# Layer one's feed-forward and layer two in one block of instructions

### What is the reference?

```python
x = x + tanh(g_xattn[0]) * differential_attention(layernorm(x), ctx, ctx, ...)
# routed and shared feed-forward of layer one
xf = layernorm(x)
shared = silu(xf @ shared_w1.T) * (xf @ shared_w2.T) @ shared_w3.T
scores = sigmoid(xf @ router_w.T)
_, top_idx = top_k(scores + expert_bias, 2)
gates = scores * one_hot(top_idx, 8).sum(axis=-2)
h1, h2 = split(einsum('td,ehd->teh', xf, w12), 2, axis=-1)
routed = einsum('teh,edh->td', silu(h1) * h2 * gates[:, :, None], w3)
x = x + tanh(g_ffn[0]) * (shared + routed)
# layer two
qh, kh, vh = heads(layernorm(x) @ W_q.T), heads(ctx @ W_k.T), heads(ctx @ W_v.T)
attn = softmax(where(mask == 0, -1e9, qh @ kh.T / sqrt(16)))
x = x + tanh(g_xattn[1]) * ((attn @ vh) @ W_o.T)
h = gelu(layernorm(x) @ w1[e] + b1[e])
x = x + tanh(g_ffn[1]) * (h @ w2[e] + b2[e])
```

### What was edited?

The blocks of layer one's feed-forward and of layer two become one. Units 0 to 12 now precede the experts (`AT` is 13), and three units follow. During the experts' loop the queues also load layer two's weights, mask, first context, b1 and b2, and ScalarE and VectorE split the four projection weights. After the experts, TensorE runs the last three units interleaved with the first batch's K, V, turned x and Q. GpSimd fetches the answers in order of batch: tiles 0 to 3 during the last units, with their combines there, and tiles 4 to 15 after them; VectorE combines these at every second head from head 2 on. The first dense weights are loaded after the last combine and split during batch 2 (it was batch 1), the second's are loaded from batch 4 (it was 3). The on-chip memory is laid out anew; the PSUM banks are shared; the dense feed-forward's hidden tile has three pairs of columns where it had four, and `back` lies over `each_down`. The diff is shown without white space changes and without the memory declarations.

```diff
...
     SHARED = FF // UH
-    AHEAD = 3
-    AT, TOTAL = AHEAD * NG, SHARED * NG
+    TOTAL = SHARED * NG
+    AT = TOTAL - NG + 1
     SLOT_TILES = 2 * B * S // P + E - 1
...
             sp.dma_start(rows[:, i % RING], slots[i * P:(i + 1) * P, :]).then_inc(rows_loaded[i % RING], 16)
+            beside(sp, i)
-        @block.gpsimd
-        def _(pool):
+    def gpsimd(pool):
         nc.gpsimd.memset(zeros[:], 0.0).then_inc(filled, 1)
...
         split(3)
-            stored(pool, SLOT_TILES)
-            for t in range(NT):
+        def fetch(t):
             wait(pool, both_added, t - FETCH + 1)
...
-            def up(v):
+        def up(v, parts_of_f=range(UC)):
             u, n = divmod(v, NG)
             k = u % 2
-                for f in range(UC):
+            for f in parts_of_f:
                 q = UC * v + f
...
         pe.wait_ge(chain, NAMED)
-            pe.wait_ge(w_split, 3)
         pe.wait_ge(each_loaded, 16 * 2 * E)
...
         pe.wait_ge(y_ready, SLOT_TILES)
-            for v in range(AT, TOTAL):
-                if v % NG == 0:
-                    pe.wait_ge(w_split, v // NG + 1)
-                up(v)
-                if v > AT:
-                    down(v - 1)
-            down(TOTAL - 1)
+        return up, down
-        @block.scalar
-        def _(act):
+    def scalar(act, beside):
         act.wait_ge(small, 32)
...
                 act.dma_start(answers[n * P:(n + 1) * P, :], y[:, n % RING]).then_inc(y_stored[n % RING], 16)
-            for v in range(AT, TOTAL):
-                unit(v, v == AT)
-            upper_half(TOTAL - 1, 1)
+            beside(act, i)
+        return gated, upper_half
-        @block.vector
-        def _(dve):
+    def vector(dve, beside):
         def moments(lot):
...
-            def combine(t, added):
+        def combine(t):
             r = t % FETCH
             dve.wait_ge(fetched[r], 32 * (t // FETCH + 1))
-                dve.wait_ge(x_added, added)
+            dve.wait_ge(x_added, TOTAL - NG + t // TILES + 1)
             row = X[:, t, :]
...
                     .then_inc(hT_ready, 1)
-            for v in range(AT, TOTAL):
-                unit(v, v == AT)
-                if v > AT:
-                    wait(dve, both_added, EARLY[v - AT - 1])
-                    add(v - 1)
-                    for t in range(EARLY[v - AT - 1], EARLY[v - AT]):
-                        combine(t, v)
-            lower_half(TOTAL - 1, 1)
-            wait(dve, both_added, EARLY[-1])
-            add(TOTAL - 1)
-            for t in range(EARLY[-1], NT):
-                combine(t, TOTAL)
+            beside(dve, i)
+        return mix, lower_half, add, combine
+    banks = (psH, psD, psM)
+    done = {"e_up": e_up, "affinity_turned": affinity_turned, "x_added": x_added, "both_added": both_added, "stored": stored,
+            "tiles": SLOT_TILES, "at": AT, "total": TOTAL, "group": TILES}
+    return {"sync": sync, "gpsimd": gpsimd, "tensor": tensor, "scalar": scalar, "vector": vector, "banks": banks,
+            "done": done}
+def second_layer(nc, A, mem, ctx, ffn):
-def second_layer(nc, A, mem):
...
     raw2 = [w[:, 1].rearrange("p (f n) -> p f n", f=FC) for w in (own_raw, later_raw)]
-        psS = [ps(f"scores{a}") for a in range(2)]
-        psT = [ps(f"turned{a}") for a in range(2)]
-        psO, psM = ps("summed"), ps("spare")
-        psK, psQ = ps("first_k"), ps("first_q")
-        psY = [psT, [psK, psQ]]
+    (psS, psT), (psO, psD), (psM, psN) = ffn["banks"]
+    psY = [psT, [psD, psN]]
...
     SPARE += [("f", e, None) for e in range(2, E)]
-        OPENING = [("K", 0, psK), ("xT", 0, psM), ("Q", 0, psQ), ("V", 0, psO)]
+    OPENING = [("K", 0, psM), ("V", 0, psN), ("xT", 0, psM), ("Q", 0, psN)]
     ORDER = [(n, k) for n, k, _ in OPENING + SPARE]
...
+    def half_pair(g):
+        return slice(g % 3 * 2, g % 3 * 2 + 2)
     def tasks(u):
...
-        def f32(ap):
-            return ap.bitcast(F32)
+    def load_w(sp, n):
+        sp.dma_start(raw_w[:, WEIGHTS.index(n)], A[f"L1_w{n}"].rearrange("(c p) n -> p c n", p=P)).then_inc(loaded[n], 16)
-        block = ctx.enter_context(nc.Block())
+    def load_ctx(sp, b):
+        wait(sp, ctx_split, b)
+        sp.dma_start(raw_c[:], ctx_v[b]).then_inc(loaded["ctx"], 16)
-        @block.sync
-        def _(sp):
-            def load_w(n):
-                sp.dma_start(raw_w[:, WEIGHTS.index(n)], A[f"L1_w{n}"].rearrange("(c p) n -> p c n", p=P))\
-                    .then_inc(loaded[n], 16)
+    def sync_beside(sp, i):
-            load_w("k")
-            load_w("v")
-            sp.dma_start(raw_m[:], A["mask_keys"].rearrange("(t q) k -> q t k", q=P)).then_inc(loaded["mask"], 16)
-            load_w("o")
+        if i in (4, 5, 6, 8):
+            load_w(sp, WEIGHTS[(4, 5, 6, 8).index(i)])
+        if i == 7:
+            load_ctx(sp, 0)
+        if i == 9:
+            sp.dma_start(raw_m, A["mask_keys"].rearrange("(t q) k -> q t k", q=P)).then_inc(loaded["mask"], 16)
+        if i == 10:
             sp.dma_start(b1_rows[:], A["L1_ffn_b1"].rearrange("e (f p) -> (e f) p", p=P)).then_inc(loaded["b1"], 16)
+        if i == 28:
+            sp.wait_ge(w_split, 4)
+            sp.dma_start(b2, A["L1_ffn_b2"].partition_broadcast(P)).then_inc(loaded["b2"], 16)
+    def sync(sp):
         def stack(name, b):
...
-            def load_ctx(b):
-                sp.wait_ge(ctx_split, b)
-                sp.dma_start(raw_c[:], ctx_v[b]).then_inc(loaded["ctx"], 16)
         def load_expert(e):
...
+        load_ctx(sp, 1)
         stack("K", 0)
         stack("Q", 0)
-            load_ctx(1)
-            sp.wait_ge(w_split, 4)
-            sp.dma_start(b2, A["L1_ffn_b2"].partition_broadcast(P)).then_inc(loaded["b2"], 16)
-            load_expert(0)
         for b in range(B):
...
             if b + 2 < B:
-                    load_ctx(b + 2)
-                if b == 3:
+                load_ctx(sp, b + 2)
+            if b == 1:
+                sp.wait_ge(done["both_added"], NT)
+                load_expert(0)
+            if b == 4:
                 wait_piece(sp, 0, 7)
...
-            split_ctx(0)
-            root(0)
+        pool.wait_ge(done["affinity_turned"], 1)
         nc.gpsimd.memset(V[:, :, :, :, DH:DH + 1], 1.0)
         nc.gpsimd.memset(V[:, :, :, :, DH + 1:32], 0.0).then_inc(padded, 1)
-            root(1)
-            split_ctx(1)
         pool.wait_ge(loaded["b2"], 16)
         nc.gpsimd.tensor_scalar(b2, b2, gates[:, 3:4], None, ALU.mult).then_inc(b2_scaled, 1)
-            pool.wait_ge(raw_loaded[0], 32)
+        pool.wait_ge(done["e_up"], done["tiles"])
+        split_ctx(0)
+        done["stored"](pool, done["tiles"])
+        for n in range(ST + 1):
+            fetch(n)
+        root(0)
+        split_ctx(1)
+        fetch(ST + 1)
+        root(1)
+        for n in range(2 * ST, NT):
+            fetch(n)
         for u in range(UNITS):
             b, i = divmod(u, H)
-                if b == 1 and i % 2 == 1:
+            if b == 2 and i % 2 == 1:
+                if i == 1:
+                    pool.wait_ge(raw_loaded[0], 32)
                 upper(0, i // 2)
...
             wait(pe, group_done, g)
+            if g == 0:
+                pe.wait_ge(done["x_added"], done["total"])
             for k in range(ST):
...
                     for t in range(2):
-                            f = 2 * p + t
-                            last = nc.tensor.matmul(psY[e % 2][q][:, 0:D], hidden[:, a, f, q * P:(q + 1) * P], W2[e % 2][:, b, f],
+                        last = nc.tensor.matmul(psY[e % 2][q][:, 0:D], hidden[:, a, g % 3 * 2 + t, q * P:(q + 1) * P],
+                                                W2[e % 2][:, b, 2 * p + t],
                                                 start=(p == 0 and n == 0 and t == 0),
...
-            pe.wait_ge(mem["ident_ready"], 1)
-            for name, k, bank in OPENING:
+        def first(n):
+            name, k, bank = OPENING[n]
             if name in ("Q", "K", "V"):
...
             task(name, k, bank)
+        one, two, three = range(done["at"], done["total"])
+        first(0)
+        shared_up(one)
+        first(1)
+        shared_up(two)
+        shared_down(one)
+        wait_empty(pe, "K", 0)
+        first(2)
+        shared_up(three, (0,))
+        wait_empty(pe, "V", 0)
+        first(3)
+        shared_up(three, (1,))
+        shared_down(two)
+        wait_empty(pe, "xT", 0)
         pe.wait_ge(loaded["b1"], 16)
-            nc.tensor.transpose(psT[1][:, 0:E * FC], b1_rows[:], ident[0:E * FC, 0:E * FC]).then_inc(b1_turned, 1)
+        nc.tensor.transpose(psM[:, 0:E * FC], b1_rows[:], ident[0:E * FC, 0:E * FC]).then_inc(b1_turned, 1)
+        shared_down(three)
         scores(0)
...
-        @block.scalar
-        def _(act):
-            act.dma_start(raw_c[:], ctx_v[0]).then_inc(loaded["ctx"], 16)
-            act.dma_start(raw_w[:, 1], A["L1_wq"].rearrange("(c p) n -> p c n", p=P)).then_inc(loaded["q"], 16)
```

(159 more changed lines are left out.)

2066 lines of the change are left out of this document (1010 added, 1056 removed).

### What did one profiled run look like?

The page is one execution under the profiler, slowest core; times in us unless marked ns, Lnnn a source line. Parts: engine busy times, 40 slices in busy tenths (PEclk is TensorE's granted clock), DMA queues, the critical chain, the costliest instruction groups (busy, mean ns, idle before and its releaser), DMA issues. The chain is left out here.

```text
span 1068.4 us, 21439 instructions
## 1 busy us (share of the span) xinstructions
PE 926.4 (87%) x6695; PEld 729.5 (68%) x6695; DVE 740.1 (69%) x2630; ACT 650.3 (61%) x1879; POOL 479.2 (45%) x716
## 2 busy tenths in 40 slices
PE   4598998999998738999899999735999999999997
PEld 4477777777775526788666667634776767769987
DVE  3699999999998645565422223654878777786775
ACT  2598988998998514322233332114777777787874
POOL 2277787777767543047400003722521111017994
PEclk9599999999999859999999999867999999999999
DMA  9889979988987049102122222349434633405550
GB/s 214 210 192 172 208 172 190 183 201 182 173 200 159 1 154 348 45 26 104 60 74 90 89 70 79 99 107 210 70 59 57 146 60 55 60 2 168 178 178 30
DMA packets 106094, 135.53 MB, mean 127 GB/s; under 512 B 10176, under 2 KB 79744, under 8 KB 105856
## 3 DMA queue, kind: packets, MB, share of 16 engines
q1 hardware_dynamic: 96208, 119.35, 48.7%
q0 software_dynamic: 3072, 8.39, 2.4%
q10 hardware_dynamic: 6704, 6.43, 1.7%
HBM read 79.87 MB, written 16.52 MB: 90 GB/s over the span
## 5 line engine op out<-in xcount | busy, mean ns | idle before, releaser
L410 ACT ACTIVATE d_Z<-d_Z,d_negmax 128x256 f32<-128x256 f32 x512 | 253.4, 498 | 31.1 <-DVE d_negmax L497 30.2
L497 DVE CUSTOM_DVE_ANT_0 d_Z<-d_scores,d_bias 128x256 f32<-128x256 f32 x512 | 191.0, 410 | 0.0
L237 POOL TENSOR_SCALAR d_second<-d_Z,d_coef,minus_lambda 128x256 f32<-128x256 f32 x256 | 141.2, 561 | 35.0 <-PE d_turned L324 23.9
L322 PE MATMUL d_turned<-ident,d_Z 128*128 128x128 f32 x512 | 129.1, 291 | 1.6 <-POOL d_second L237 1.6
L1686 ACT ACTIVATE p_Z<-p_Z,p_negmax 128x256 f32<-128x256 f32 x256 | 114.7, 500 | 14.9 <-DVE p_negmax L1829 13.9
L324 PE MATMUL d_turned<-ident,d_second 128*128 128x128 f32 x512 | 122.3, 278 | 0.0
L1829 DVE CUSTOM_DVE_ANT_0 p_Z<-p_scores,p_bias 128x256 f32<-128x256 f32 x256 | 97.0, 417 | 21.5 <-PE p_scores L1510 21.5
L764 PE MATMUL r_up<-r_xT,r_Wup 128*128 128x512 f32 x384 | 93.7, 401 | 5.8 <-POOL r_Wdown L681 5.2
L714 POOL DMA_INDIRECT r_each_up<-r_answers,r_spot_i x32 | 33.0, 1031 | 143.6 <-issue 143.3
L410 ACT ACTIVATION_READ_ACCUMULATOR d_Z<-d_Z,d_negmax 128x1 f32 x512 | 96.7, 189 | 0.0
L312 PE MATMUL d_scores<-d_k_st,d_q_st 48*128 48x256 f32 x512 | 65.9, 337 | 33.2 <-DVE d_negmax L497 27.0
(11 more groups left out here) (262 smaller groups left out, 2065.0 us busy)
## 6 DMA issues: line engine op xcount, KB each, us to landing
d_bias<-in_mask_full SPq DMA_DIRECT2D x64, 512.0 KB, 6.7
d_k_st<-d_k_src SPq DMA_DIRECT2D x96, 128.0 KB, 5.7
d_q_st<-d_q_src SPq DMA_DIRECT2D x96, 128.0 KB, 6.6
p_wide<-p_source SPq DMA_DIRECT2D x96, 128.0 KB, 4.6
p_own_raw<-in_L_ffn_w SPq DMA_DIRECT2D x10, 1024.0 KB, 8.3
p_PT<-in_L_ffn_w SPq DMA_DIRECT2D x6, 1024.0 KB, 6.5
r_slots<-r_zeros SPq DMA_DIRECT2D x1, 4992.0 KB, 18.6
r_rows<-r_slots SPq DMA_DIRECT2D x39, 128.0 KB, 2.0
```

The costliest lines, as they stand in the source:

```text
L237: last = nc.gpsimd.tensor_scalar(second[:, v % 2, q, :], Z[:, v % 4, 1, q, :], coef[:, v % 4, q:q + 1], mem["minus_lambda"][:, v % H:v % H ...
L322: nc.tensor.matmul(out, Z[:, u % 4, 0, q, k * P:(k + 1) * P], ident[:], is_transpose=True, start=True, stop=False)
L410: last = nc.scalar.activation(Z[:, u % 4, m, q, :], Z[:, u % 4, m, q, :], ACT.Exp, bias=negmax[:, u % 4, m, q:q + 1], scale=-1.0, accum_ou ...
L497: nc.vector.tensor_tensor_reduce(Z[:, u % 4, m, q, :], psS[u % 2][m][:, q * S:(q + 1) * S], bias[:, u % MASKS, q, :], -1.0, FLT_MAX, ALU.a ...
```

### How fast was the old version?

| | before |
|---|---|
| time, median of 3 (lowest to highest) | 1069.69 us (1069.43 to 1073.84) |
| the profiled execution: its time, its span | 1070.14 us, 1068.4 us |
| TensorE matmul, busy | 926.4 us (87%) |
| VectorE, busy | 740.1 us (69%) |
| ScalarE, busy | 650.3 us (61%) |
| GpSimd, busy | 479.2 us (45%) |
| granted clock, mean | 0.948 of full speed |
| feed-forward block of layer one, from the first r_ row to the last combine | 386 to 703 us |
| layer two, to the end | 703 to 1068 us |

### What was expected?

No engine was taken as full between experts and heads, and TensorE as bounding the later stages. 46 us less, minus 10 added ahead and 6 given back, nets 30: 1069.7 to 1040 us, range 1030 to 1053.

### Did it help?

Faster: a run takes 2.3% less time than it did.

The changed kernel takes 1045.71 us (median of 4, 1042.57 to 1049.28) against 1070.99 before (median of 4); the ratio is 0.9765, 95% interval 0.9738 to 0.9792. The profiled execution is the slowest of the four (1049.28 us, span 1047.5), so the gain between the two profiles is 20.9 us where the medians give 25.

What follows compares the result with a forecast made beforehand.

Steps and rivals of the forecast that it cites:

- Nothing is full between the experts and the heads, and 46 us go there: Experts' end to first turned head: no engine full, 41.5 us in place of 87.5, so 46 us less.
- VectorE starts on scores 38 us after the experts: After the experts: three units, projections and the last add, then VectorE's first score about 38 us after the experts.
- Unit 12 ahead of the experts costs 8.5, its weights being split in time, and the work beside the experts 1.5: Before the experts: unit 12, weights split by 520.4, adds 8.5 us; loads and small splits beside them may add 1.5.
- the 10 foreseen: Up to the experts' end: 10 us added by unit 12 and the loads and splits beside the experts.
- The combines give back 6 us in the early heads: Early heads: twelve combines bring 11.5 us of VectorE work; 6 us of the gain allowed as lost, including waits.
- The sum gave 3: Early heads: VectorE at 1.73 us per head against 1.6 loses 3 us, before allowing for waits in its order.
- VectorE as a limit for all 24 heads: Early heads: with 0.48 us more per head, VectorE at 1.73 us becomes the limit for 24 heads.
- The rest keeps its length: Remaining attention and dense feed-forwards: bounded by TensorE, they keep their lengths and merely start earlier.
- The way to the other side, a lower clock through the heads: Attention's 205 us: TensorE's clock falls to 0.8, costing over 40 us, ending near 1083; chance of slower 0.03.
- the forecast 30: Whole kernel: net gain of 30 us, 36 gained between experts and heads less 6 given back.

Runs made afterwards that it cites:

- the six variants: The changed kernel with combines before the heads, projections late, whole opening late (fetches prompt or not), combines of 8 columns, or an add moved ahead; 1043.13 to 1068.50 us.

### Why was the prediction right, with three terms off?

The main cause of the gain: the stretch from the end of the experts to the first head's score on VectorE fell from 78.5 to 43.3 us. In the kernel before it was a chain: the answers' combines ended 51.6 us after the experts, and only then did layer two load, split, project and stack, for 26.8 us up to the first score. In the changed kernel that opening runs beside the experts and the last units, and twelve of the sixteen tiles' answers are fetched and combined during the heads; the last fetch ends at 727.9, 22 us behind the first score. Unit 12, one of the four units that followed the experts, now stands ahead of them and is paid for there with 8.3 us.

Both steps matter, but the runs don't price them cleanly. With the twelve combines put back ahead of the heads the kernel took 1066.1 us, 20.4 more than the changed kernel's 1045.7. That is too much for the combines' place: this kernel's GpSimd pauses between fetches for two batches' statistics, so its last combine ended 67.9 us after the experts where the kernel before, fetching without a pause, had 51.6. An estimate from these rows is that some 16 us of the price are that order, and the combines' place is 8. With the opening's loads, splits and projections put back behind the units, and the fetches left prompt, it took 1066.0, 20.3 more; the start of the heads is 14.4 us of this, and most of the rest goes, by the timeline, to one GpSimd operation of 5.5 us (the scaling of b2) that held a combine, a meeting that neither the kernel before nor the changed one has. That run also had one add moved ahead, which by itself starts the heads 4.9 us earlier. By these figures (14.4 against 8 us at the start of the heads) the opening is the larger part and the answers the smaller, and the two measured prices must not be added. Putting unit 12 back alone, and fetching without a pause with the combines ahead of the heads, were not tried; the exact shares stay open.

Point by point.

- *Nothing is full between the experts and the heads, and 46 us go there.* The place was right, the size not. I took the first turned head before from the chain of waits, at 739.0 us; the first transpose of the heads started at 735.1, and the chain had merely entered later. That is 3.9 us too many. The stretch to the first turned head went from 83.6 to 45.2 us, 38.4 less.
- *VectorE starts on scores 38 us after the experts.* It was 43.3. The step missed is that TensorE's last down matmuls need their bank emptied by the add of the unit before, which stands in VectorE's queue behind two combines and the normalising of batch 1; TensorE sat idle for 5.6 us and then took 4.6 us for what takes 3.0 at full clock. With that add alone moved ahead the start came at 38.4 us, the median time at 1044.4.
- *Unit 12 ahead of the experts costs 8.5, its weights being split in time, and the work beside the experts 1.5.* The unit took 8.3 us (its first matmul at 524.3, the unit before at 515.9) and its weights were split 2.6 us before TensorE came to it, at 521.6. The experts' loop took 110.5 us as before, so the 1.5 was not needed. The whole stretch was 12.3 us longer in the profiled run, against the 10 foreseen, and 8.4 to 10.3 in the profiles of the six variants.
- *The combines give back 6 us in the early heads.* From the first turned head to the last weighing matmul the heads took 226.3 us before and 232.9 after, 6.6 more, near the 6. That it came so near is partly luck: counted from the first score it is 3.4, and the other 3.2 are only that the first turned head now follows its score after 1.9 us and not after 5.1. The sum gave 3, and the 6 was an allowance. With the twelve combines cut to 8 of 256 columns the heads took 4.0 us less, 230.8 from the first score against 231.4 before, so the combines account for all of the 3.4. The lead over the kernel before is 25.3 us at the weighing of the first four heads, 20.9 at that of the fourth group, and stays 20.7 to 20.9 to the end although three tiles were still to be combined. VectorE as a limit for all 24 heads, as I had put it, did not show; the loss fell in the first 20.
- *The rest keeps its length.* It did: 107.0 and 106.7 us.
- *The way to the other side, a lower clock through the heads.* It did not come; the mean granted clock went from 0.948 to 0.951. Short dips to 0.5 (1.2 GHz) behind waits of TensorE did cost: in one, at 730 to 737 us, sixteen weighing matmuls took 1.9 us that take 1.0 at full clock.

Net: 38.4 off, 12.3 on, 1.1 of a shorter first stage and 6.3 given back (6.6 in the heads, 0.3 returned behind them) make the 20.9 of the profiled run. The 9.1 that this lacks of the forecast 30 are the misread 3.9, the 3.7 by which the first turned head came later than worked out, 2.3 more ahead of the experts and 0.3 in the heads, less the 1.1. The profiled run's stretch up to the experts' end was 2.0 to 3.9 us longer than in the six variants, which is the likely reason why the median's gain is nearer 25; the medians' runs themselves were not profiled.

The case for more is weak. Starting the heads 4.9 us earlier returned only 1.3 us in the median (not distinguishable from none), since the heads then reached batch 2 before GpSimd, whose root for it sat behind 24 fetches and kept VectorE waiting for 3.5 us. What a better order on GpSimd would bring was not tried. There is room in it: in the changed kernel it issued no fetch from 684.6 to 697.5 us, 11.7 of them idle for batch 1's statistics, with 24 fetches waiting behind.

### What carries over to other kernels?

When a serial stretch holds two chains on different engines, price each by putting it back alone, and then check that the run differs in nothing else: here both prices came to 20 us of a gain of 24 to 25, and each held something that the kernel before did not have, a pause in GpSimd's queue (some 16 us) or one of its operations meeting a combine (about 5). Date the first use of a stage from the view of its own instructions, not from where a chain of waits enters it. And when an add or a copy both feeds the next stage and empties a bank, put it ahead of work for a later batch in the in-order queue; then look at which engine's queue the earlier start runs into.

### What did the runs show of the hardware?

- A VectorE operation that read two operands of on-chip memory (a combine, 0.48 us) took 4.20 us while GpSimd's scaling of 128x2048 elements (5.46 us) ran. In the kernel before, scores that read PSUM and one such operand kept 0.41 us beside the same scaling. The Trainium skill, page "SBUF — State Buffer", section "Who interferes with whom", says that a VectorE instruction with two SBUF inputs contends with a GpSimd instruction that reads SBUF, and that their shared port pair is an exclusive lock; this case's traces agree in which operations were held. The combine's row begins 0.18 us before the scaling's and ends 1.4 us before it (739.2 against 740.6), so they show neither which issued first nor a wait to the other's end.
- An indirect DMA, two of which fetch one tile's answers, occupied GpSimd for 0.95 us in most cases, and in a row they came every 1.25 us. From issue to landing the 32 took 2.7 to 6.8 us, median 4.4. The second of tile 1 was used 6.7 us after its issue (669.82 to 676.53), with the DMA engines' busy share at 0.97 from 669 to 676.5 us and K's stacks in flight. The Trainium skill, page "DMA: Bandwidth & Descriptors", section "Anatomy of one DMA — SWDGE (gpsimd) path", gives 2.0 us plus the bytes at 436 GB/s, an estimate of 2.3 us for these 128 KB; the measurement decides, and it is about three times that for this one and twice for the median.
- TensorE's granted clock fell from 2.4 to 1.2 GHz (1.00 to 0.50 in the windows) after short idle stretches among the heads. About the 12th head, where a combine and batch 2's statistics stand ahead of a score, it fell in the changed kernel and in every variant with full combines among the heads, and not in the two without them (the combines put ahead of the heads, or cut to 8 columns); in the changed kernel it was back at full after some seven microseconds (about 730.4 to 737.3).
